# Linear attention in plain fp32 with heads in pairs and token columns sorted modulo four, and the second half's norm behind the first half's routing

## The chip, the cores and the metric

The kernel runs as one program on one core of a Trainium2 chip. Its engines run side by side, each through its own list of instructions, and meet at semaphores: TensorE (PE, with PEld for its loads of weights), VectorE (DVE), ScalarE (ACT), GpSimd (POOL) and SyncE (SP), which issues transfers. The metric is the device time of one execution in microseconds (us); the time before is the median of 3 runs.

## What is computed

The network has five layers over 32 x 64 x 16 x 16 inputs: a position code, a convolutional attention, a causal attention, a mixture of 16 experts with 2 for each token, a linear attention, and a second mixture. The last three work on 8192 tokens of 64 channels. The change is in the linear attention, whose reference is:

```python
def _L3_attn_ref(x, qkv_w, qkv_b, lunchbox, proj_w, proj_b):
    B, N, DIM, H, R = (8, 1024, 64, 8, 32)
    Bsz, Nseq, C = x.shape
    D, Rr = lunchbox.shape
    Hh = qkv_w.shape[1] // (2 * D)
    scale = max(D, Rr) ** (-0.5)
    h = x @ qkv_w + qkv_b
    h = jnp.transpose(h, (0, 2, 1)).reshape(Bsz, 2, Hh, D, Nseq)
    q, v = (h[:, 0], h[:, 1])
    attn = jnp.einsum('bhdn,dr->bhrd', q, lunchbox) * scale
    res = jnp.einsum('bhrd,bhdn->bhnd', attn, v)
    out = res.reshape(Bsz, Nseq, Hh * D) @ proj_w + proj_b
    return out
...
    t = t + _L3_attn_ref(_ln_t(t), L3_attn_qkv_w, L3_attn_qkv_b, L3_attn_lunchbox, L3_attn_proj_w, L3_attn_proj_b)
    t = t + _L3_ffn_ref(_ln_t(t), L3_ffn_gate_w, L3_ffn_gate_b, L3_ffn_w1, L3_ffn_w2, L3_ffn_w3)
```

Nothing couples q and v but sums: with the sum over the tokens of q, and the sum of lunchbox over its 32 columns, every value channel of a head and a batch gets one factor, the gain. What is left is (value + bias) x gain, and the projection of a reshaped result. The reshape takes `res` as (tokens, heads x 64) after an order in which head, token and channel are mixed: a row of the projection's input is eight neighbouring groups of 64 values, and with the values kept channel by channel the projection reads every fourth token column (and, below, two neighbours make the two halves of a pair).

## The kernel before

The program is written by hand, without a scheduler: each engine's list stands in a block of the stage, and its order there is the order in which it runs. `stage_linear` is the stage of the change. It splits the batches into two parts. Within a part the steps are, with the names of the code:

- The norm (`ln.part_vector`, L676 to L689 on VectorE, squares and roots on ScalarE) writes `l_xn`. TensorE transposes it (L1501), and ScalarE copies the result to `l_xT`, channels on the partitions and tokens along the row, four copies of 512 columns (L1601).
- `prepare` (VectorE, once, L1620 to L1630) builds the weights: `l_wv`, zero but for the two diagonal blocks of 64 x 64, and `l_pw`, the projection's weights split into a rounded part and the rest.
- `gains`: VectorE sums the tokens (L1635), TensorE multiplies by the q weights (L1510), VectorE finishes the gain.
- A part has four chunks k of 512 columns. For each of 8 heads `value` multiplies 512 columns by the 128-row block-diagonal weights in fp32 (TensorE, L1521), and VectorE makes (v + bias) x gain of it, `l_vg` (L1646). ScalarE rounds that to `l_vh` (L1586, the type fp32r, which TensorE multiplies in one pass), and VectorE subtracts to get the rest, `l_vl` (L1655).
- `project` multiplies both by the projection's weights, eight steps with two matmuls each (L1534), which read every fourth column. ScalarE adds the bias and writes `l_oT` (`out_rows`, L1594, 128 partitions x 256). `turn` transposes this back in eight steps (L1547), and VectorE adds it to X (`residual`, L1664, four additions of 256).
- TensorE runs these staggered: each step of its loop takes a value of chunk k+1, a projection of k and a turn of k-1.

Between the parts the first half of the second mixture is routed (`mix_next.route_vector` on VectorE, `route_tensor` and `route_scalar` on the others): norm, logits (L1061 on TensorE, read at L1239), the two best experts, the slot of each token (L1282). GpSimd then writes part 0's tokens to the slots by 64 indirect transfers (L1029). A callback runs on VectorE between the norm and the logits: `last_tokens` adds the last results of the first mixture (`combine`, L1358 and L1359) and makes the norm of part 1. During part 0 GpSimd fetches those results (L1041). After the stage all engines meet at a barrier (L1756), behind which the second mixture begins with VectorE's L676.

## Time and profile before

| what | value |
|---|---|
| median of 3 runs | 1080.63 us (1074.47 to 1080.84) |
| the profiled execution's own time | 1085.81 us |
| its span | 1084.0 us |
| mean granted clock of TensorE | 0.759 |
| `stage_linear`, part 0 of the attention | 521.9 to 616.2 us |
| routing between the parts | 616.2 to 674.7 us |
| part 1 of the attention | 674.7 to 754.6 us |
| barrier, then the second mixture | from 767.0 us |
| TensorE busy in these three stretches | 73.1, 18.8 and 69.6 us |
| VectorE busy in them | 65.8, 55.6 and 51.5 us |
| GpSimd busy in them | 64.9, 3.4 and 61.7 us |

The profiled execution is the one that the rows below come from; times in it count from the start of the span. A busy time says how long an engine had work, not whether the end waited for it: in the middle stretch VectorE is busy nearly throughout, in the two others TensorE.

### The profile page before, as it was taken

To read this page: it belongs to the slowest core of one execution; us is meant where nothing else is said; L and a number is where in the kernel's file an instruction comes from. 1 tells how busy PE (TensorE), PEld (TensorE's weight loads), DVE (VectorE), ACT (ScalarE), POOL (GpSimd) and SP (SyncE) were. 2 spreads that over 40 slices of the span, in tenths; PEclk is the share of its full clock that TensorE was granted. 3 is DMA by queue.
4 is the path that set the end of the run, shared out by engine and by line. 5 is a ranking of instruction groups with operands and counts; after the bars stand their busy time and mean duration, and the time that the engine had idled before them with its cause. 6 is when DMAs were issued, how large, how long until landed. Compare 5 with 4: busy or idle time off the path is not lost. (4 is left out here: it accounts for less than half of the span.)

```text
span 1084.0 us, 12320 instructions
## 1 busy us (share of the span) xinstructions
PE 589.3 (54%) x3397; PEld 478.5 (44%) x3397; DVE 699.6 (65%) x1125; ACT 406.8 (38%) x688; POOL 596.7 (55%) x559
## 2 busy tenths in 40 slices
PE   3887937040302785875299551996227875882000
PEld 3786935040301675775244241443227865882000
DVE  6377782959620885889777599764468874895111
ACT  1363234042201774774243231332317654771000
POOL 0143331504777777777577202777007777775775
PEclk9998967555655997998589855898559896996555
DMA  4003950001113897785711000111116975882211
GB/s 113 6 1 55 350 186 1 1 1 65 57 48 105 256 286 220 226 256 150 115 26 25 11 1 10 49 46 51 49 39 215 289 230 176 248 240 59 54 35 38
DMA packets 126199, 118.91 MB, mean 110 GB/s; under 512 B 24917, under 2 KB 111525, under 8 KB 126147
## 3 DMA queue, kind: packets, MB, share of 16 engines
q1 hardware_dynamic: 56104, 54.93, 16.6%
q10 hardware_dynamic: 53659, 38.16, 12.3%
q0 software_dynamic: 16384, 25.20, 8.6%
q8 instruction: 23, 0.38, 0.1%
q14 instruction: 29, 0.24, 0.1%
HBM read 42.73 MB, written 44.04 MB: 80 GB/s over the span
## 5 line engine op out<-in xcount | busy, mean ns | idle before, releaser
L1029 POOL DMA_INDIRECT blocks_x<-L_ffnmhl,L_ffnslot x192 | 201.1, 1047 | 160.6 <-DVE L_ffnslot L1282 103.0
L1041 POOL DMA_INDIRECT gy_last<-blocks_y,L_ffnslot x128 | 128.4, 1003 | 52.7 <-issue 38.4
L1041 POOL DMA_INDIRECT L_ffngy<-blocks_y,L_ffnslot x128 | 133.6, 1044 | 39.0 <-issue 39.0
L1082 PE MATMUL L_ffnps<-ident,L_ffnxb 128*128 128x128 f32 x384 | 66.8, 305 | 132.1 <-DMA L_ffnxb<-blocks_x 122.1
L1298 DVE TENSOR_TENSOR L_ffnwr<-L_ffnwb,L_ffnwr 128x640 fp32r<-128x640 f32 x96 | 78.6, 821 | 73.4 <-ACT L_ffnwr L1151 72.6
L1098 PE MATMUL L_ffnps<-L_ffnxt,L_ffnwr 128*128 128x256 f32 x768 | 120.0, 302 | 3.0 <-ACT L_ffngate L1167 2.7
L1029 POOL DMA_INDIRECT blocks_x<-L_ffnlhl,L_ffnslot x64 | 67.1, 1048 | 83.3 <-DVE L_ffnslot L1282 64.1
L1151 ACT CAST L_ffnwr<-L_ffnwb 128x640 fp32r<-128x640 f32 x96 | 69.8, 727 | 113.8 <-issue 88.3
L1082 PEld LDWEIGHTS L_ffnps<-ident,L_ffnxb 128*128 128x128 f32 x384 | 45.7, 154 | 142.4 <-issue 109.3
L1098 PEld LDWEIGHTS L_ffnps<-L_ffnxt,L_ffnwr 128*128 128x128 f32 x768 | 102.8, 200 | 4.3 <-issue 3.1
L1109 PE MATMUL L_ffnps<-L_ffnwr,L_ffnhlo 128*128 128x128 f32 x384 | 94.0, 283 | 0.0
L1109 PE MATMUL L_ffnps<-L_ffnwr,L_ffnhh 128*128 128x128 f32 x384 | 90.0, 270 | 6.3 <-DVE L_ffnhlo L1311 5.6
L1305 DVE TENSOR_TENSOR L_ffnhid<-L_ffngate,L_ffnps 128x512 f32<-128x512 f32 x96 | 65.5, 685 | 38.5 <-ACT L_ffngate L1167 38.0
L1109 PEld LDWEIGHTS L_ffnps<-L_ffnwr,L_ffnhh 128*128 128x128 f32 x384 | 76.1, 198 | 8.4 <-issue 6.8
L1586 ACT CAST l_vh<-l_vg 128x512 fp32r<-128x512 f32 x64 | 39.6, 619 | 98.2 <-DVE l_vg L1646 98.2
L1109 PEld LDWEIGHTS L_ffnps<-L_ffnwr,L_ffnhlo 128*128 128x128 f32 x384 | 76.1, 198 | 0.0
L1162 ACT CAST L_ffnxt<-L_ffnps 128x512 fp32r<-128x512 f32 x96 | 56.2, 586 | 49.4 <-PE L_ffnps L1082 41.4
L1521 PE MATMUL l_ps<-l_xT,l_wv 128*128 128x512 f32 x128 | 71.8, 655 | 1.2
L1055 PE MATMUL L_ffnps<-ident,L_ffnmhl 128*128 128x128 f32 x96 | 20.5, 395 | 90.9 <-DVE L_ffnmhl L1224 67.3
L1321 DVE TENSOR_REDUCE L_ffnyb<-L_ffnps 128x256 f32<-128x512 f32 x96 | 65.7, 684 | 3.3 <-PE L_ffnps L1109 3.0
L1646 DVE SCALAR_TENSOR_TENSOR l_vg<-l_ps,lw_bv,l_gain 128x512 f32<-128x512 f32 x64 | 48.0, 749 | 29.5 <-PE l_ps L1521 29.5
L1311 DVE TENSOR_TENSOR L_ffnhlo<-L_ffnhid,L_ffnhh 128x512 fp32r<-128x512 f32 x96 | 65.7, 685 | 0.4
(293 smaller groups left out, 1367.5 us busy)
## 6 DMA issues: line engine op xcount, KB each, us to landing
L_ffnwb<-WR SPq DMA_DIRECT2D x192, 160.0 KB
L_ffnxb<-blocks_x ACTq DMA_DIRECT2D x96, 256.0 KB
blocks_x<-zeros SPq DMA_DIRECT2D x2, 6144.0 KB, 29.7
blocks_y<-L_ffnyb ACTq DMA_DIRECT2D x96, 128.0 KB
WR<-in_L_ffn_w SPq DMA_DIRECT2D x10, 512.0 KB, 10.0
blocks_x<-L_ffnmhl,L_ffnslot POOLq DMA_INDIRECT x192, 2.2
Xc<-in_x SPq DMA_DIRECT2D x4, 512.0 KB, 7.7
L_ffngy<-blocks_y,L_ffnslot POOLq DMA_INDIRECT x128
```

Source lines behind the costliest of these rows:

```text
L1029: pool.indirect_dma_start(self.XD[part], bass.IndirectOffsetOnAxis(self.slot[:, part, k, t:t + 1], 0), self.HL[part][:, t].rearrange("p a ...
L1041: pool.indirect_dma_start(self.GY[part][:, k, t], None, self.YD[part], bass.IndirectOffsetOnAxis(self.slot[:, part, k, t:t + 1], 0)).then_ ...
L1082: ins = pe.transpose(ps[:, j % 2, s * P:(s + 1) * P], self.xb[:, j % 4, s], K["ident"][:])
L1098: ins = pe.matmul(ps[:, bank + j % 2, slots], self.wr[:, j % 4, k, b, c0:c0 + HID], x[:, slots], start=(k == 0), stop=(k == 1))
L1109: ins = pe.matmul(o, h[:, j % 2, s * P:(s + 1) * P], self.wr[:, j % 4, :, s * P // BS, 2 * HID:WC], start=(k == 0), stop=(k == 1))
L1151: act.copy(self.wr[:, j % 4, 0], self.wb[:, j % 4]).then_inc(self.w_hi, 1)
L1162: act.copy(self.xt[:, j % 2], ps[:, j % 2, :]).then_inc(self.xt_out, 1)
L1298: dve.tensor_tensor(self.wr[:, j % 4, 1], self.wb[:, j % 4], self.wr[:, j % 4, 0].bitcast(F32), ALU.subtract).then_inc(self.w_lo, 1)
L1305: dve.tensor_tensor(self.hid[:, j % 2], self.gate[:, j % 2], ps[:, 4 + j % 2, :], ALU.mult).then_inc(self.prod, 1)
L1311: dve.tensor_tensor(self.hlo[:, j % 2], self.hid[:, j % 2], self.hh[:, j % 2].bitcast(F32), ALU.subtract).then_inc(self.h_lo, 1)
L1321: dve.tensor_reduce(self.yb[:, j % 4].rearrange("p (s c) -> p s c", c=C), y, AX.X, ALU.add).then_inc(self.y_out, 1)
L1521: pe.matmul(ps[:, n % 2, :], wv[:, h].rearrange("p a c -> p (a c)"), xT[:, BC * (k % KP):BC * (k % KP + 1)].rearrange("p b n -> p (b n)"), ...
```

## The change

Heads are taken in pairs: two matmuls of 64 rows with the raw weights, one on partitions 0 to 63 and one on 64 to 127 of the same columns, into two banks, take the place of two of 128 rows with zeros in half of each. ScalarE sorts the columns of `l_xT` modulo four when it copies them out of PSUM, in two copies of 256 for one of 512. The split into `l_vh` and `l_vl` is gone: `l_vg` is kept for a whole chunk, and the projection is eight fp32 matmuls with zero-padded weights (`l_pwb`), which read runs of 32 columns. `turn` is a matmul by `l_twin`, two identities on top of each other, which adds the two halves, and gets two banks in turn. `residual` makes two additions of 512. The norm of part 1, with its transposes and copies, stands behind the whole routing of part 0; `combine` stays where it was. `load_linear` issues 18 transfers, not 10. The core of the diff:

```diff
-                def value(n):
-
-                    k, h = n // H3, n % H3
+                def value(k, h):
+
+                    n = k * HP + h
                     if n >= 2:
-                        pe.wait_ge(v_ev, n - 1)
-                    if k % KP == 0 and h < 2:
+                        pe.wait_ge(v_ev, 2 * (n - 1))
+                    if k % KP == 0 and h == 0:
                         pe.wait_ge(xt_ev, k + KP)
-                    pe.matmul(ps[:, n % 2, :], wv[:, h].rearrange("p a c -> p (a c)"),
-                              xT[:, BC * (k % KP):BC * (k % KP + 1)].rearrange("p b n -> p (b n)"), start=True, stop=True
-                              ).then_inc(v_mm, 1)
+                    for par in range(2):
+                        rows = slice(par * C, (par + 1) * C)
+                        pe.matmul(ps[:, n % 2 * 2 + par, :], wraw[rows, 1, h].rearrange("p a c -> p (a c)"),
+                                  xT[rows, BC * (k % KP):BC * (k % KP + 1)].rearrange("p b n -> p (b n)"),
+                                  start=True, stop=True).then_inc(v_mm, 1)
...
-                        pe.wait_ge(vl_done, k * H3 + (half + 1) * H3 // 2)
-                    for part, v in enumerate((vh, vl)):
-                        v = v[:, k % 2].rearrange("p h n -> p (h n)")
-                        ins = pe.matmul(ps[:, 3 + 2 * (k % 2) + half, :], pw[:, jj].rearrange("p a c -> p (a c)"),
-                                        v[:, half * 2048 + jj:(half + 1) * 2048:4],
-                                        start=(jj == 0 and part == 0), stop=(jj == 3 and part == 1))
...
+                        pe.wait_ge(v_ev, 2 * HP * (k + 1))
+                    ins = pe.matmul(ps[:, 4 + k % 2, :], pwb[:, step].rearrange("p a c -> p (a c)"),
+                                    vg[:, k % 2, par].rearrange("p h (b j m) -> p (h b) j m", j=4, m=32)[:, :, jj],
+                                    start=(step == 0), stop=(step == H3 - 1))
...
                         pe.wait_ge(o_ev, 4 * (k + 1))
-                        if k >= 1:
-                            pe.wait_ge(t_ev, 2 * k)
-                    ins = pe.transpose(ps[:, (7, 2)[b // 2], step % 4 * P:(step % 4 + 1) * P],
-                                       oT[:, k % 2, b, par].rearrange("p h m -> p (h m)"), K["ident"][:])
+                        if k >= 2:
+                            pe.wait_ge(t_ev, 2 * (k - 1))
+                    ins = pe.matmul(ps[:, 6 + k % 2, step * C:(step + 1) * C],
+                                    oT[:, k % 2, b, par].rearrange("p a h m -> p (a h m)"), twin[:], start=True, stop=True)
...
                         for step in range(H3):
-                            if k + 1 < (part + 1) * KP:
-                                value((k + 1) * H3 + step)
+                            if k + 1 < (part + 1) * KP and step % 2 == 0:
+                                value(k + 1, step // 2)
...
-                        mix_next.route_tensor(pe, 0, next_tokens)
+                        mix_next.route_tensor(pe, 0)
+                        next_tokens()
...
-                        act.copy(xT[:, 4 * (k % KP):4 * (k % KP) + 4].rearrange("p b n -> p (b n)"), ps[:, k % 2, :]).then_inc(xt_ev, 1)
+                        for u in range(2):
+                            ins = act.copy(xT[:, 4 * (k % KP) + 2 * u:4 * (k % KP) + 2 * u + 2].rearrange("p b (j m) -> p b j m", j=4),
+                                           ps[:, k % 2, 2 * u * P:2 * (u + 1) * P].rearrange("p (b m j) -> p b j m", b=2, j=4))
+                        ins.then_inc(xt_ev, 1)
...
+                    for u in range(2):
+                        x = X[:, 2 * k + u].rearrange("p a (b c) -> p b a c", b=2)
+                        t = ps[:, 6 + k % 2, u * 4 * C:(u + 1) * 4 * C].rearrange("p (b a c) -> p b a c", b=2, a=2)
+                        dve.tensor_tensor(x, x, t, ALU.add).then_inc(t_ev, 1)
+
+                def last_rows():
                     mix.combine(dve, then, PARTS - 1)
-                    ln.part_vector(dve, then, 1)
...
-                        mix_next.route_vector(dve, then, 0, last_tokens)
+                        mix_next.route_vector(dve, then, 0, last_rows)
+                        ln.part_vector(dve, then, 1)
```

TensorE's list at the first turn of the loop, where chunk 2's first value stands ahead of chunk 1's first projection. Before:

```order
L1521 MATMUL l_ps<-l_xT,l_wv 128x512
L1534 MATMUL l_ps<-l_vh,l_pw 128x512
L1534 MATMUL l_ps<-l_vl,l_pw 128x512
L1547 MATMUL l_ps<-ident,l_oT 128x128
L1521 MATMUL l_ps<-l_xT,l_wv 128x512
```

And now:

```order
L1522 MATMUL l_ps<-l_xT,lw_wraw 128x512 x2
L1533 MATMUL l_ps<-l_vg,l_pwb 128x512
L1546 MATMUL l_ps<-l_twin,l_oT 128x64
L1533 MATMUL l_ps<-l_vg,l_pwb 128x512
L1546 MATMUL l_ps<-l_twin,l_oT 128x64
```

Two values, the pair of 64 rows each, now stand side by side, and the next pair follows after two projections and two turns; a projection is one matmul and not two.

VectorE's list between the parts, from the last addition of `combine` on. Before, the norm of part 1 (`l_s`, `l_xn`) stands between it and the reading of the logits (L1239), and the sums (L1635) follow the routing's last cast (L1290):

```order
L1359 TENSOR_TENSOR X<-X,gy_last 128x512
L676 TENSOR_REDUCE l_s<-X 128x16
L677 TENSOR_SCALAR l_s<-l_s 128x16
...
L689 TENSOR_TENSOR l_xn<-l_xT,l_r 128x8x64 x2
L1239 TENSOR_TENSOR l_vg<-l_ps,L_ffngb 128x512
...
L1290 CAST L_ffnowner<-L_ffnlownf 128x48
L1635 TENSOR_REDUCE l_sx<-l_xT 128x16
```

And now, where the lines of the routing have numbers lower by one and the sums are L1629:

```order
L1358 TENSOR_TENSOR X<-X,gy_last 128x512
L1238 TENSOR_TENSOR l_vg<-l_ps,L_ffngb 128x512
...
L1289 CAST L_ffnowner<-L_ffnlownf 128x48
L676 TENSOR_REDUCE l_s<-X 128x16
L677 TENSOR_SCALAR l_s<-l_s 128x16
...
L689 TENSOR_TENSOR l_xn<-l_xT,l_r 128x8x64 x2
L1629 TENSOR_REDUCE l_sx<-l_xT 128x16
```

The norm has moved as a block from ahead of the logits to behind the routing's last cast, directly ahead of the sums.

## Rows read from the trace of the kernel before

**Rows 1.** Windows: us, busy time and count of each engine, clock, DMA share, GB/s.
```profile
542.50:547.90 5.40, 5.40 (x8) 2.20 (x9) 2.68 (x5) 1.24 (x2) 3.88 (x6) 0.50 0.14 24
555.00:587.00 32.00, 30.24 (x74) 13.22 (x72) 24.90 (x40) 14.11 (x26) 24.69 (x25) 1.00 0.13 25
612.80:614.70 1.90, 1.77 (x8) 1.41 (x8) 0.04 (x1) 0.00 (x0) 0.00 (x0) 0.56 0.00 0
```

**Rows 2.** Timeline of TensorE, part 0: start, busy us, instruction, count, [idle before <-releaser].
```profile
539.05 3.57 PE L1510 MATMUL l_ps<-l_sx,l_wq 128*128 128x16 f32 x16 [4.19 <-DVE l_sx L1635]
542.46 12.48 PE L1521 MATMUL l_ps<-l_xT,l_wv 128*128 128x512 f32 x18
554.37 1.02 PE L1534 MATMUL l_ps<-l_vh,l_pw 128*128 128x512 f32 x1
...
555.68 1.04 PE L1521 MATMUL l_ps<-l_xT,l_wv 128*128 128x512 f32 x2
...
557.46 1.04 PE L1521 MATMUL l_ps<-l_xT,l_wv 128*128 128x512 f32 x2
...
569.92 0.29 PE L1547 MATMUL l_ps<-ident,l_oT 128*128 128x128 f32 x1
...
571.81 0.29 PE L1547 MATMUL l_ps<-ident,l_oT 128*128 128x128 f32 x1
...
587.31 0.30 PE L1547 MATMUL l_ps<-ident,l_oT 128*128 128x128 f32 x1 [2.08 <-DVE X L1664]
...
604.63 0.29 PE L1547 MATMUL l_ps<-ident,l_oT 128*128 128x128 f32 x1
...
605.67 0.29 PE L1547 MATMUL l_ps<-ident,l_oT 128*128 128x128 f32 x1
...
612.85 1.77 PE L1547 MATMUL l_ps<-ident,l_oT 128*128 128x128 f32 x8 [1.72 <-DVE X L1664]
```

**Rows 3.** Timeline of VectorE, from the stage's start to the second mixture's.
```profile
521.89 1.22 DVE L676 TENSOR_REDUCE l_s<-X 128x16 f32<-128x1024 f32 x1 [2.16 <-PEq L1756]
...
532.83 0.91 DVE L1620 MEMSET l_wv<- 128x1024 f32 x1 [0.16 <-issue]
...
614.66 1.54 DVE L1664 TENSOR_TENSOR X<-X,l_ps 128x256 f32<-128x256 f32 x4 [1.96 <-PE l_ps L1547]
...
640.86 1.22 DVE L676 TENSOR_REDUCE l_s<-X 128x16 f32<-128x1024 f32 x1
...
651.52 0.68 DVE L1239 TENSOR_TENSOR l_vg<-l_ps,L_ffngb 128x512 f32<-128x512 f32 x1
...
670.20 0.18 DVE L1282 CAST L_ffnslot<-L_ffnlslotf 128x32 int32<-128x32 f32 x1
...
674.72 2.28 DVE L1635 TENSOR_REDUCE l_sx<-l_xT 128x16 f32<-128x2048 f32 x1
...
767.04 1.22 DVE L676 TENSOR_REDUCE L_ffns<-X 128x16 f32<-128x1024 f32 x1 [12.44 <-PEq L1756]
```

**Rows 4.** Timeline of TensorE between the parts: the last logits.
```profile
638.50 3.58 PE L1061 MATMUL l_ps<-L_ffngwr,l_vh 128*128 128x32 f32 x16
```

**Rows 5.** Timeline of GpSimd: the last of the stage's 64 scatters.
```profile
755.98 0.96 POOL L1029 DMA_INDIRECT blocks_x<-L_ffnlhl,L_ffnslot  x1 [0.30 <-issue]
```

**Rows 6.** Timeline of ScalarE in part 0: the token copies and two output rows.
```profile
534.24 1.25 ACT L1601 COPY l_xT<-l_ps 128x512 f32<-128x512 f32 x2 [0.41 <-PE l_ps L1501]
...
601.18 0.83 ACT L1594 ACTIVATE l_oT<-l_ps,lw_pbias 128x256 f32<-128x256 f32 x2
```

**Rows 7.** The page's groups: count | busy us, mean ns | idle before, releaser.
```profile
L1646 DVE SCALAR_TENSOR_TENSOR l_vg<-l_ps,lw_bv,l_gain 128x512 f32<-128x512 f32 x64 | 48.0, 749 | 29.5 <-PE l_ps L1521 29.5
```

**Rows 8.** Timeline of TensorE in the first stage, at a change of the tile's shape.
```profile
16.38 0.42 PE L180 MATMUL n_ps<-ident,n_w 128*128 128x128 f32 x1
16.73 4.43 PE L182 MATMUL n_ps<-n_taps,n_selx 25*80 25x8 f32 x32
```

**Rows 9.** Waits of SP, 138 to 225 us: total us, times, longest us.
```profile
SPq L768 <- PEq L768: 56.8, 1, 56.8
```

More of the change, by code:

```diff
@@ L789, in _ @@
                                  ).then_inc(loaded, 16)
-                load_linear(sp, A, LW, later, (zeroed, 3))
+                load_linear(sp, A, LW, later)
             @block.gpsimd
@@ L1508, in sums @@
                     pe.wait_ge(sx_ready, part + 1)
-                    for h in range(H3):
-                        ins = pe.matmul(ps[:, 2, h * BP:(h + 1) * BP], wq[:, h].rearrange("p a c -> p (a c)"),
+                    for h in range(HP):
+                        ins = pe.matmul(ps[:, 7, h * BP:(h + 1) * BP], wraw[:, 0, h].rearrange("p a c -> p (a c)"),
                                         sx[:, part * BP:(part + 1) * BP], start=True, stop=True)
                     ins.then_inc(g_mm, 1)
-                def value(n):
-                    k, h = n // H3, n % H3
+                def value(k, h):
+                    n = k * HP + h
@@ L1605, in _ @@
                     for k in range(part * KP, (part + 1) * KP):
-                        for h in range(H3):
-                            high(k, h)
-                            if k % KP and h in (3, 7):
-                                out_rows(k - 1, h // 4)
-                    for half in range(2):
-                        out_rows((part + 1) * KP - 1, half)
+                        out_rows(k)
                     if part == 0:
-                        mix_next.route_scalar(act, 0, lambda: tokens(1))
+                        mix_next.route_scalar(act, 0)
+                        tokens(1)
             @block.vector
@@ L1619, in prepare @@
                 def prepare():
-                    then(dve.memset(wv[:], 0.0))
+                    dve.memset(oT[:], 0.0).then_inc(w_ready, 1)
+                    then(dve.memset(pwb[:], 0.0))
                     for k in range(2):
                         rows = slice(k * C, (k + 1) * C)
-                        dve.tensor_copy(wv[rows, :, k, :], wraw[rows, H3:2 * H3, :]).then_inc(w_ready, 1)
-                    dve.tensor_copy(wq[:], wraw[:, 0:H3, :].unsqueeze(2).to_broadcast([P, H3, 2, C])).then_inc(w_ready, 1)
-                    then(dve.tensor_copy(pw[:, :, 0, :], praw[:]))
-                    dve.tensor_tensor(pw[:, :, 1, :], praw[:], pw[:, :, 0, :].bitcast(F32), ALU.subtract).then_inc(w_ready, 1)
+                        dve.tensor_copy(pwb[rows, :, k, :], praw[rows]).then_inc(w_ready, 1)
+                    dve.tensor_tensor(twin[:], K["ident"][:, 0:C], K["ident"][:, C:P], ALU.add).then_inc(w_ready, 1)
                     then(dve.tensor_reduce(ls[:], lb[:], AX.X, ALU.add))
@@ L1652, in low, with value @@
-                def low(n):
-                    dve.wait_ge(vh_done, n + 1)
-                    dve.tensor_tensor(vl[:, n // H3 % 2, n % H3], vg[:, n % 4], vh[:, n // H3 % 2, n % H3].bitcast(F32),
-                                      ALU.subtract).then_inc(vl_done, 1)
+                def value(k, h):
+                    n = k * HP + h
+                    if k >= 2 and h == 0:
+                        dve.wait_ge(o_mm, k - 1)
+                    for par in range(2):
+                        dve.wait_ge(v_mm, 2 * n + par + 1)
+                        dve.scalar_tensor_tensor(
+                            out=vg[:, k % 2, par, h].rearrange("p (b n) -> p b n", b=BC),
+                            in0=ps[:, n % 2 * 2 + par, :].rearrange("p (b n) -> p b n", b=BC), scalar=bv[:, h:h + 1],
+                            in1=gain[:, h, BC * k:BC * (k + 1)].unsqueeze(2).to_broadcast([P, BC, P]),
+                            op0=ALU.add, op1=ALU.mult).then_inc(v_ev, 1)
@@ L1658, in residual @@
                 def residual(k):
                     dve.wait_ge(t_mm, k + 1)
-                    for half in range(2):
-                        for u in range(2):
-                            x = X[:, 2 * k + u].rearrange("p a (b c) -> p a b c", b=2)
-                            t = ps[:, (7, 2)[u], :].rearrange("p (b a h c) -> p h a b c", b=2, a=2, h=2)[:, half]
-                            ins = dve.tensor_tensor(x, x, t, ALU.add)
-                            if half:
-                                ins.then_inc(t_ev, 1)
-                        if not half:
-                            then(ins)
@@ L1680, in _ @@
                         mix_next.split_gate(dve)
-                        mix_next.route_vector(dve, then, 0, last_tokens)
+                        mix_next.route_vector(dve, then, 0, last_rows)
+                        ln.part_vector(dve, then, 1)
                     gains(part)
-                    value(part * KP * H3)
-                    for n in range(part * KP * H3, (part + 1) * KP * H3):
-                        if (n + 1) % (KP * H3):
-                            value(n + 1)
-                        low(n)
-                        k = n // H3
-                        if n % H3 == H3 - 1 and k % KP >= 2:
+                    for k in range(part * KP, (part + 1) * KP):
+                        for h in range(HP):
+                            value(k, h)
+                        if k % KP >= 2:
                             residual(k - 2)
```

94 lines of the change are left out of this document (40 added, 54 removed).

## The prediction

> **What bounds the kernel now.** I read the stages first and then, inside the linear attention and the routing between its two parts, the timelines of the engines one by one. Only one stretch is changed, from 521.9 us to where the second mixture starts.
>
> Each part of the attention is a TensorE chain. In [rows 2] the first value matmul starts at 542.46, the first projection at 554.37, the first turn at 569.92, and the last eight turns at 612.85. The reader is to see the beat: 1.78 us a step from 555.68 to 557.46, and 1.89 with a turn. So a turn in the loop is 0.11. A step without value is 1.04 (604.63 to 605.67); less the turn, the two projections take 0.93, and the value matmul has 1.78 - 0.93 = 0.85. That is two passes of about 0.43. VectorE stops this chain where a turn needs the banks that the residual still reads, 2.08 us at 587.31.
>
> Between the parts VectorE works without a break [rows 3]: first the norm of the routing, then the combine, the attention's own norm of part 1 (640.86 to 651.52, 10.66 us), and only then the logits, which TensorE had ready at 638.50 + 3.58 = 642.08 [rows 4]. The slots come out at 670.20 and start 64 scatters on GpSimd, the last of which ends at 755.98 + 0.96 = 756.94 [rows 5], 86.7 us later. The attention itself ends earlier, at 767.04 - 12.44 = 754.60. **The last scatter therefore sets when mixture 2 starts**: VectorE goes on at 767.04, 10.1 us after it. Where the scatters don't end last, the nearest restart row shows 2.16 us after VectorE (521.89, [rows 3]).
>
> **Part 1: the norm moved.** The logits are read at 642.3 (TensorE's end and a hand-off) where it was 651.52: 9.2 us. Slots, scatters and their end move by the same 9.2, to 747.7; plus 10.1, the scatters allow a restart at 757.8. On the other path the routing ends 9.2 earlier (674.72 to 665.5), and then come the norm, 10.66, and what it used to hide: transposes and copies to the channel-major tokens. In part 0 the norm was done when the preparation began, at 532.83, and the last copy at 534.24 + 1.25 = 535.49 [rows 6], 2.7 later. ScalarE now writes two pieces of 256 for one of 512, 0.83 by the output rows at 601.18 for 0.62, on each of the last two chunks, so I take 3.4. So sums of part 1 begin at 665.5 + 10.7 + 3.4 = 679.6 rather than 674.72, 4.9 later. TensorE's transposes and ScalarE's copies move with it on their queues; no indirect transfer lies behind them.
>
> **Part 2: the attention of one part.** I call D the time by which part 0's attention ends earlier than 616.20 (614.66 + 1.54, [rows 3]).
> - Start: the sums need half the instructions, of the 16 in 3.57 us at 539.05: -1.8. The preparation clears three 1024-wide pieces and not one (0.91 each, [rows 3]), and drops copies and a split of nearly that size: +0.7. Values start at 541.4.
> - Values: eight 128-row matmuls become eight of 64 rows, in pairs. The nearest row is the pass of 0.43; four of them one after the other give 1.72 a pair. The granted clock is 0.50 (1.2 GHz) from 542.5 to 547.9 and 1.00 (2.4 GHz) from 555 [rows 1]; 5.4 us at half speed add 2.7. Five pairs stand ahead of the first projection: 541.4 + 8.6 + 2.7 = 552.7.
> - Projection: eight fp32 matmuls at 0.86, 6.9 a chunk, against 8 x 0.93 = 7.4. Chunk 0 needs 6.9 and three more pairs, 5.2: done at 564.8. ScalarE's four output rows (4 x 0.42 [rows 6] and a hand-off, 1.9) fit beside the next pair and projection, 2.6; first turn at 567.4.
> - Turn: two passes for one, 0.22. A whole chunk is 6.9 + 6.9 + 1.8 = 15.5, to 582.9 (587.31 before). The next lacks one pair and has a new wait of 1.0, ScalarE's 1.9 against one projection of 0.86: 597.7. Then seven projections, eight turns and ScalarE's 1.9: 9.7, to 607.4 (612.85 before).
> - Tail: the last turns run after a stall at a clock of 0.56 [rows 1], 8 in 1.77 us; 16 passes take 3.4. Two residual additions of 512 are 2 x 0.75 by the value operation's row [rows 7], 1.5. End 612.4. **D = 3.8.**
>
> At no cost: VectorE's subtractions and ScalarE's casts go, but they lay beside TensorE; per chunk VectorE now has 10 x 0.75 = 7.5 us under TensorE's 15.5, which is also why the waits for the residual go. If TensorE got twice as fast there, VectorE would be next. SP's queue gets eight more issues; behind the ten of before it waits 56.8 us for the end of the causal attention [rows 9], and the weights are used at 539. Without that gap each issue would delay the next stage's first loads by its own length.
>
> **The sum.** Scatters allow 757.8 - D. The attention, shortened twice and without preparation in part 1, allows 754.60 + 4.9 - 0.7 + 2.2 - 2D = 761.0 - 2D. With D = 3.8: 754.0 and 753.4. The restart moves from 767.04 to 754.0, 13.0 us; what follows shifts whole. The profiled execution, 1085.81 us, would be 1072.8. It is 5.2 above the median of the runs, and from 1080.63 I forecast **1067**.
>
> The pair is the unknown. From below, perfect overlap gives 0.86. From above, the row where the tile changes starts its matmul 0.35 after the one before [rows 8]. A pass of 128 columns takes 1.77/8 = 0.22 at the slower clock and 0.11 in the loop [rows 2], so 0.13 to 0.24 are extra, twice for each of the 11 pairs that lie between projections: 2.9 to 5.3 us. Then D = 0.9 to -1.5, restart 759.2 to 764.0 by the attention, time 1072.8 to 1077.6. I take no extra, as the stream of 128-row passes with new weights shows no gap, and keep both ends. The Trainium skill says, in "TensorEngine Tiling (Array Packing)", Tiling Modes, that changing the tiling mode drains the engine: a rule against this change. By it the sum would be 1072.8 or more; the row agrees in sign and cannot say how much of its extra is a first load of weights.
>
> **The rivals.**
> 1. *The two halves of a pair run beside each other.* The second pass of the lower half streams while the first of the upper does; they use different rows and banks, as the code shows. A pair is then 3 x 0.43 = 1.29, with two changes at the lower price 1.55. VectorE limits the first pairs to 2 x 0.75, so I give all five together 2.2. D = 3.8 + 2.2 + 11 x 0.17 = 7.9 with changes, 3.8 + 16 x 0.43 = 10.7 without: restart 749.9 or 747.1 by the scatters, time 1063.5 or 1060.7. For it: nothing in rows and banks conflicts. Against: no row shows two such passes side by side. The Trainium skill states, in "TensorE: Matmul & The Clock Gate", Part 3, that weight loads and matmuls of different row groups overlap; no run here shows it yet.
> 2. *Pairs are slower than one after the other (the other side).* If the engine empties at each tile and a pass then waits for its weights, the price is that of passes limited by their weights: 3.57/16 = 0.22 at half clock [rows 2], on four passes a pair. Pair 2.60, D = 3.8 - 16 x 0.88 = -10.3; the attention counts twice and restarts mixture 2 at 781.6: 1095. It decides from a pair of 2.15 on (761.0 - 2D = 767.04, D = -3.0). At half that price it breaks even. Against: in the loop loads lie under passes.
> 3. *The attention gains nothing*: new waits for ScalarE, or a later rise of the clock, eat the 3.8. D = 0, the norm alone: restart 761.0, 1074.6. Here the change does only half of what it says.
>
> **How the numbers follow.** Chances: one after the other 0.44 (two thirds of it without the extra, 1066 to 1069; one third 1070 to 1077), overlap 0.38 (1060 to 1065), slower pairs 0.09 (1080 to 1095), nothing gained 0.09 (1074 to 1076). The range 1058 to 1078 holds the first, the second and the last, with the bounds of the pair; it leaves out the slower pairs and some tails. One per cent, about what a measurement can tell here, is 1069.8: faster takes the overlap and the larger share of the forecast, 0.66; within 1% the dearer changes, the third rival and the mild end of the second, 0.26; slower the rest, 0.08.
>
> **What would show it.** After: the logits' first addition starts right behind the combine, at about 642 minus D, and the norm behind the owner cast. The steady beat of two projections, two turns and a pair: 1.72 + 0.44 + 1.72 = 3.9 (forecast), 3.4 to 3.7 (overlap), 4.1 to 4.4 (changes paid), 4.8 (slower pairs). A value's start to start of 0.43 for all four passes supports the forecast; 0.86 for three intervals contradicts it. The last scatter should end near 744, and mixture 2 start 10 us behind. I am wrong if the clock stays at half in the loop (every term but the scatters doubles), if VectorE waits ahead of the logits, or if the restart is not tied to the last scatter.

## The result and the profile after

The changed kernel takes **1048.09 us**, against 1080.63 before: a ratio of 0.971 (95% interval 0.9683 to 0.9737), 32.5 us less. The forecast was 1067 with a range of 1058 to 1078, so the direction was right, the size missed by 19 us, and the time lies below the range. The profiled execution took 1046.02 us, with a span of 1044.2; it lies 2.1 below its median, where that of before lay 5.2 above. Differences between these two traces therefore hold about 7 us that the medians don't have, and I read the stage, not the span. The stage runs from VectorE's first instruction of the linear attention to the restart, the start of the second mixture behind the barrier.

TensorE in the loop of part 0, as [rows 2] for before: start, busy us, instruction, count.

```profile
558.03 1.13 PE L1522 MATMUL l_ps<-l_xT,lw_wraw 64*128 64x512 f32 x4
559.09 1.12 PE L1533 MATMUL l_ps<-l_vg,l_pwb 128*128 128x512 f32 x2
560.05 0.33 PE L1546 MATMUL l_ps<-l_twin,l_oT 128*128 128x64 f32 x2
560.22 1.08 PE L1533 MATMUL l_ps<-l_vg,l_pwb 128*128 128x512 f32 x2
561.13 0.33 PE L1546 MATMUL l_ps<-l_twin,l_oT 128*128 128x64 f32 x2
561.39 0.70 PE L1522 MATMUL l_ps<-l_xT,lw_wraw 64*128 64x512 f32 x2
...
592.87 2.00 PE L1546 MATMUL l_ps<-l_twin,l_oT 128*128 128x64 f32 x16 [1.61 <-ACT l_oT L1591]
```

The beat, one round of TensorE's loop with a pair, two projections and two turns, is 561.39 - 558.03 = 3.36, where the forecast had 3.9 and the rival of overlap 3.4 to 3.7. The pair's four passes are through in 1.06 (558.03 to 559.09); one after the other they would need 1.72. In the trace the first passes of the two halves start at 558.03 and 558.04, the second ones at 558.56 and 558.57: the halves run wholly beside each other. The last line shows the new wait for ScalarE, and a tail (the last chunk's turns) of 2.00 us where I had taken 3.4. The window of that tail has a clock of 1.00 (the third figure from the end), where [rows 1] had 0.56:

```profile
592.80:595.00 2.20, 2.00 (x16) 1.86 (x16) 0.09 (x1) 0.02 (x1) 1.69 (x2) 1.00 0.16 30
```

VectorE, the rows that answer to [rows 3], and GpSimd's last scatter, as [rows 5]:

```profile
515.38 1.22 DVE L676 TENSOR_REDUCE l_s<-X 128x16 f32<-128x1024 f32 x1 [1.56 <-PEq L1736]
...
594.91 0.75 DVE L1652 TENSOR_TENSOR X<-X,l_ps 128x256 f32<-128x256 f32 x2 [2.85 <-PE l_ps L1546]
...
621.64 0.69 DVE L1238 TENSOR_TENSOR l_vg<-l_ps,L_ffngb 128x512 f32<-128x512 f32 x1 [1.35 <-PE l_ps L1060]
...
640.32 0.18 DVE L1281 CAST L_ffnslot<-L_ffnlslotf 128x32 int32<-128x32 f32 x1
...
644.84 1.21 DVE L676 TENSOR_REDUCE l_s<-X 128x16 f32<-128x1024 f32 x1
...
658.98 2.29 DVE L1629 TENSOR_REDUCE l_sx<-l_xT 128x16 f32<-128x2048 f32 x1 [3.34 <-ACT l_xT L1599]
...
722.39 0.75 DVE L1652 TENSOR_TENSOR X<-X,l_ps 128x256 f32<-128x256 f32 x2 [2.99 <-PE l_ps L1546]
733.93 1.22 DVE L676 TENSOR_REDUCE L_ffns<-X 128x16 f32<-128x1024 f32 x1 [10.79 <-PEq L1736]
```

```profile
722.88 0.96 POOL L1028 DMA_INDIRECT blocks_x<-L_ffnlhl,L_ffnslot  x1 [0.30 <-issue]
```

Counted from the stage's own start, part 0 ends at 80.3 us (595.66 - 515.38) and not 94.3: D, the time by which it ends earlier, is 14.0, not 3.8. The logits are read 26.0 us after that (35.3 before), the slots come 44.7 after (54.0 before), the norm follows behind the cast, and the sums of part 1 wait 3.34 for ScalarE's copies. The last scatter ends at 722.88 + 0.96 = 723.84, VectorE goes on 10.1 later. The stage is 218.6 us long and was 245.2: **26.6 us less**. The table carries the same readings for all kernels that follow, in us from the start of the linear attention's stage; "outside" is the span less the stage. Each ratio is taken against runs of before beside that kernel, whose medians lie between 1080.63 and 1083.78, so where the two differ the ratio tells more than the difference of two medians.

| kernel | median us | ratio to before | part 0 ends | scatters start, after part 0 | 64 scatters | last scatter ends | part 1 ends | mixture 2 starts | outside |
|---|---|---|---|---|---|---|---|---|---|
| before | 1080.63 | 1 | 94.3 | 54.5 | 86.3 | 235.1 | 232.7 | 245.2 | 838.8 |
| changed | 1048.09 | 0.971 | 80.3 | 45.1 | 83.1 | 208.5 | 207.8 | 218.6 | 825.7 |
| e1, norm alone | 1070.75 | 0.9915 | 95.1 | 45.5 | 87.7 | 228.3 | 238.7 | 239.6 | 831.3 |
| e2, norm put back | 1057.83 | 0.9795 | 79.7 | 54.5 | 82.4 | 216.6 | 202.3 | 226.6 | 834.0 |
| e3, full rows | 1057.47 | 0.9805 | 89.1 | 43.8 | 83.1 | 216.0 | 222.9 | 226.0 | 826.1 |
| e4, pairs split | 1071.71 | 0.9917 | 94.8 | 43.8 | 83.1 | 221.6 | 235.2 | 236.1 | 835.7 |
| e5, before and idle matmuls | 1076.93 | 0.9966 | 94.7 | 54.5 | 86.1 | 235.3 | 233.6 | 245.4 | 831.8 |
| e6, changed and idle matmuls | 1046.48 | 0.9683 | 80.0 | 43.8 | 83.1 | 207.0 | 206.5 | 217.0 | 822.4 |
| e7, subtraction added | 1061.87 (one run) | | 87.4 | 43.8 | 86.3 | 217.4 | 221.1 | 227.5 | 832.5 |
| e8, scatters split | 1041.35 | 0.9605 | 80.2 | 45.1 | 52.6 (of 40) | 177.9 | 207.9 | 208.8 | 835.7 |
| e9, tuned | 1045.78 | 0.9661 | 78.1 | 45.1 | 83.1 | 206.3 | 204.8 | 216.4 | 829.7 |
| e10, all together | 1030.75 | 0.9515 | 78.1 | 43.9 | 52.6 (of 40) | 174.5 | 201.4 | 202.3 | 826.2 |

The last column spans 822 to 839 us though none but e5, e6, e8 and e10 change anything there: one execution differs from another by several us in the other stages. That is why the stage is read from the traces and the sum from the medians. In all twelve traces the restart is the later of two moments, the last scatter's end plus 10.1 us or the attention's end plus 0.9.

### The profile page after: what moved, and what is told of

The parts are those of the page before. It is cut to its first block and busy times, and to the rows that moved or that the text cites. A ratio compares the mean times of both kernels' runs of the same rounds, so it can differ in the third digit from the quotient of the medians.

```text
span 1044.2 us, 12173 instructions
## 1 busy us (share of the span) xinstructions
PE 556.8 (53%) x3445; PEld 457.3 (44%) x3445; DVE 653.5 (63%) x1044; ACT 368.2 (35%) x632; POOL 586.8 (56%) x558
## 5 line engine op out<-in xcount | busy, mean ns | idle before, releaser
L1040 POOL DMA_INDIRECT gy_last<-blocks_y,L_ffnslot x128 | 126.0, 984 | 54.8 <-issue 38.4
L1040 POOL DMA_INDIRECT L_ffngy<-blocks_y,L_ffnslot x128 | 130.2, 1017 | 39.0 <-issue 39.0
L1081 PEld LDWEIGHTS L_ffnps<-ident,L_ffnxb 128*128 128x128 f32 x384 | 45.5, 153 | 137.6 <-issue 110.7
L1028 POOL DMA_INDIRECT blocks_x<-L_ffnlhl,L_ffnslot x64 | 63.9, 998 | 62.7 <-DVE L_ffnslot L1281 43.5
L1641 DVE SCALAR_TENSOR_TENSOR l_vg<-l_ps,lw_bv,l_gain 128x512 f32<-128x512 f32 x64 | 44.7, 746 | 41.2 <-PE l_ps L1522 41.2
L1533 PE MATMUL l_ps<-l_vg,l_pwb 128*128 128x512 f32 x128 | 68.3, 626 | 0.5 <-DVE l_vg L1641 0.5
L1054 PE MATMUL L_ffnps<-ident,L_ffnmhl 128*128 128x128 f32 x96 | 17.2, 344 | 89.0 <-DVE L_ffnmhl L1223 64.8
L1172 ACT CAST L_ffnhh<-L_ffnhid 128x512 fp32r<-128x512 f32 x96 | 59.5, 620 | 3.0 <-PE L_ffnps L1108 1.7
## 6 DMA issues: line engine op xcount, KB each, us to landing
WR<-in_L_ffn_w SPq DMA_DIRECT2D x10, 512.0 KB, 10.2
```

Of the source, the lines that this page charges most:

```text
L1028: pool.indirect_dma_start(self.XD[part], bass.IndirectOffsetOnAxis(self.slot[:, part, k, t:t + 1], 0), self.HL[part][:, t].rearrange("p a ...
L1040: pool.indirect_dma_start(self.GY[part][:, k, t], None, self.YD[part], bass.IndirectOffsetOnAxis(self.slot[:, part, k, t:t + 1], 0)).then_ ...
L1081: ins = pe.transpose(ps[:, j % 2, s * P:(s + 1) * P], self.xb[:, j % 4, s], K["ident"][:])
L1172: act.copy(self.hh[:, j % 2], self.hid[:, j % 2]).then_inc(self.h_hi, 1)
L1533: ins = pe.matmul(ps[:, 4 + k % 2, :], pwb[:, step].rearrange("p a c -> p (a c)"), vg[:, k % 2, par].rearrange("p h (b j m) -> p (h b) j m ...
```

## The experiments

Theory A at this point: the halves of a pair run wholly beside each other, which shortens each part by what a pair one after the other was over-priced; the moved norm gives the slots about 9 us; the last scatter sets the restart. The rivals: the short beat comes from the end of the split into high and low, or the moved norm gave most.

### e1: the norm moved, and nothing else

```diff
                     mix.combine(dve, then, PARTS - 1)
-                    ln.part_vector(dve, then, 1)
...
                         mix_next.route_vector(dve, then, 0, last_tokens)
+                        ln.part_vector(dve, then, 1)
```

and the transposes and copies behind the routing in the same way.

> The kernel before, with one edit: the norm of part 1, its transposes and its copies stand behind the first half's routing. Theory A (the moved norm is the smaller part; the pairs gave the rest): slots 9.2 us earlier, sums of part 1 about 4.4 later, the attention ends last and mixture 2 starts about 5.8 us earlier than in the kernel before: 1075. Rival B (the moved norm gave most of the 32 us, since the attention's beat hardly matters behind the scatters): 1050 to 1058. Rival C (the norm exposed costs what the slots gain): 1080.

Measured: 1070.75, ratio 0.9915 (0.9881 to 0.9949). In the trace the stage is 239.6 long, 5.6 less than before; A had 5.8. Rivals B and C fall. VectorE at the end of the stage:

```profile
757.35 1.54 DVE L1666 TENSOR_TENSOR X<-X,l_ps 128x256 f32<-128x256 f32 x4 [1.25 <-PE l_ps L1547]
759.79 1.22 DVE L676 TENSOR_REDUCE L_ffns<-X 128x16 f32<-128x1024 f32 x1 [0.91 <-PEq L1758]
```

Here the attention ends last, and the second mixture starts 0.9 us behind it; the scatters had ended 10.4 us earlier, at 228.3 against 238.7. So the two ways to the restart are: last scatter + 10.1, or end of the attention + 0.9. I had taken 2.2 for the second. What the 10.1 consist of, no run here shows. The median lies 4.3 under what the stage explains (1080.6 - 5.6 = 1075.0), which the interval just reaches; e5 and e6 come back to that.

### e2: the norm put back, in the changed kernel

```diff
                     mix.combine(dve, then, PARTS - 1)
+                    ln.part_vector(dve, then, 1)
...
                         mix_next.route_vector(dve, then, 0, last_rows)
-                        ln.part_vector(dve, then, 1)
```

with the transposes and copies inside the routing again.

> The changed kernel, with the norm of part 1 put back between the combine and the logits. Theory A: the last scatter still sets the restart and comes 9.3 us later, since VectorE again makes 10.7 us of norm ahead of the logits: 1057. Rival B (the moved norm gave most): 1070 or more. Rival C (with the short attention the exposed norm costs as much as the slots gain): 1048 to 1051.

Measured: 1057.83, ratio 0.9795 (0.9735 to 0.9854), 9.7 above the changed kernel; A had 9.3. The scatters start 54.5 us after part 0, as before, and the restart comes 8.1 us later than in the changed kernel (226.6 against 218.6). With the norm ahead of the logits the attention is done at 202.3, 14 us before the last scatter. The moved norm is worth 8 to 10 us here and 5.6 us alone: in e1 the long attention, with the norm now ahead of its part 1, ends last and takes the rest.

### e3: all 128 rows for each value matmul

```diff
-                        pe.matmul(ps[:, n % 2 * 2 + par, :], wraw[rows, 1, h].rearrange("p a c -> p (a c)"),
-                                  xT[rows, BC * (k % KP):BC * (k % KP + 1)].rearrange("p b n -> p (b n)"),
+                        pe.matmul(ps[:, n % 2 * 2 + par, :], wz[:, par, h],
+                                  xT[:, BC * (k % KP):BC * (k % KP + 1)].rearrange("p b n -> p (b n)"),
```

> The changed kernel, with each value matmul over all 128 rows: the same 512 columns and output, weights zero in the other half (they are made by ScalarE while VectorE is in the norm). Theory A (two halves run wholly beside each other): a pair takes 1.72 us and not 1.06, the beat of two projections, two turns and a pair 4.0 and not 3.37, each part about 10 us longer, the attention ends last and counts twice less the 8 us that it stood ahead: about 1060. Rival B (the beat is short because the split into high and low is gone, the halves gain nothing): beat 3.4, 1048.

Measured: 1057.47, ratio 0.9805 (0.9742 to 0.9868), 9.4 above the changed kernel. TensorE in the loop:

```profile
564.90 1.94 PE L1522 MATMUL l_ps<-l_xT,l_wz 128*128 128x512 f32 x4
566.67 1.02 PE L1533 MATMUL l_ps<-l_vg,l_pwb 128*128 128x512 f32 x2
567.53 0.33 PE L1546 MATMUL l_ps<-l_twin,l_oT 128*128 128x64 f32 x2
567.70 1.08 PE L1533 MATMUL l_ps<-l_vg,l_pwb 128*128 128x512 f32 x2
568.62 0.33 PE L1546 MATMUL l_ps<-l_twin,l_oT 128*128 128x64 f32 x2
568.78 0.65 PE L1522 MATMUL l_ps<-l_xT,l_wz 128*128 128x512 f32 x1
```

The four passes now take 1.77, the beat 3.88: the forecast's beat to a hundredth, though by errors that cancel, as a turn adds less than its 0.22 and the pair and the projections take a little more. Rival B falls. Part 0 ends at 89.1, so without any overlap D is 5.2, near the 3.8 that I had worked out for that case. The halves alone are 8.8 us in part 0. Of these, 0.4 are the tail, which takes 2.42 here behind the same wait:

```profile
603.45 2.42 PE L1546 MATMUL l_ps<-l_twin,l_oT 128*128 128x64 f32 x16 [1.61 <-ACT l_oT L1591]
```

The restart moves by 7.5 us only: it is set by the scatters again (216.0 + 10.1), and not by the attention counted twice, as I had expected. The scatters see the 8.8 once, less 1.3, as VectorE did not have to wait for the logits in this trace (43.8 after part 0 against 45.1).

### e4: a projection between the halves of a pair

```diff
-                            if k + 1 < (part + 1) * KP and step % 2 == 0:
-                                value(k + 1, step // 2)
+                            if k + 1 < (part + 1) * KP:
+                                value(k + 1, step // 2, (step % 2,))
```

> The changed kernel, with a projection between the two halves of each pair in the loop (same instructions, other order; the pairs ahead of the first projection stay together). Theory A (the halves overlap only side by side, and each change of the tile costs 0.1 us): a pair with two projections and two turns takes 1.72 + 0.4 + 1.9 + 0.3 = 4.3 us, 11 pairs make a part 10 us longer: 1060 to 1062. Against the run with 128 rows it tells the price of a change apart: 0.1 each makes its beat 0.3 to 0.4 longer. Rival B (the order does not matter, the engine finds the halves by itself over a projection): beat 3.4, 1048.

Measured: 1071.71, ratio 0.9917 (0.9888 to 0.9945). Same instructions, 23.6 us more, and rival B falls. TensorE:

```profile
570.40 1.12 PE L1522 MATMUL l_ps<-l_xT,lw_wraw 64*128 64x512 f32 x2
571.45 1.13 PE L1533 MATMUL l_ps<-l_vg,l_pwb 128*128 128x512 f32 x2
572.41 0.33 PE L1546 MATMUL l_ps<-l_twin,l_oT 128*128 128x64 f32 x2
572.68 1.12 PE L1522 MATMUL l_ps<-l_xT,lw_wraw 64*128 64x512 f32 x2
573.73 1.13 PE L1533 MATMUL l_ps<-l_vg,l_pwb 128*128 128x512 f32 x2
574.69 0.33 PE L1546 MATMUL l_ps<-l_twin,l_oT 128*128 128x64 f32 x2
574.95 0.69 PE L1522 MATMUL l_ps<-l_xT,lw_wraw 64*128 64x512 f32 x1
```

One half by itself takes 1.05 (570.40 to 571.45), as long as two side by side in the changed kernel. The beat is 574.95 - 570.40 = 4.55. From the three beats the price of a change of the tile, from 64 rows to 128 or back, can be had: e3 has none and 3.88; e4 has as many passes, none side by side, and four changes, so (4.55 - 3.88) / 4 = 0.17 each. The changed kernel has two changes, 0.34, and its beat is 3.36, so the overlap saves 3.88 + 0.34 - 3.36 = 0.86, a whole half. My expectation of 0.1 a change was too low (it gave 4.3); the 0.13 to 0.24 from [rows 8] in the prediction had it. In this kernel part 0 ends at 94.8, as late as before, and the attention (235.2 + 0.9) sets the restart: the stage is 236.1 long where the norm alone (e1) has 239.6, and the times of the two are within 1 us of each other. The stage explains 17.6 of the 23.6 us; about 4 of the rest are the second mixture's logits, which are read 25.6 us after its start in this trace and 21.3 in the changed kernel's. The next two runs are about these.

### e5 and e6: idle matmuls ahead of the second mixture's logits

```diff
+        if self.L == "L3_ffn" and part == 1:
+            for _ in range(10):
+                pe.matmul(ps[:, 7, :], K["ident"][:], K["reset"][:], start=True, stop=True)
```

in `route_tensor`, once in the kernel before (e5) and once in the changed one (e6). The stage explains 26.6 of the 32.5 us; this is about the rest.

> The kernel before, with ten idle fp32 matmuls of 512 columns (their result is never read) ahead of the second mixture's logits, while VectorE is in the norm and TensorE has nothing to do. The changed kernel gained about 6 us more than its stage shows; in the profiles the logits of the second mixture were read 25.7 us after its start before and 21.3 after. Theory A (the 6 us are these logits at half clock in most executions of the kernel before): read at about 20.5, time 1081 less 5: 1076. Rival B (the 6 us came from somewhere else or are chance): the time of the kernel before, 1079 to 1082.

> The same ten idle matmuls in the changed kernel. Theory A (its logits run at the full clock anyhow after some 3 us): 1 us, 1047. Rival B (both kernels have the slow logits about equally often): 1043 to 1045.

Measured: e5 1076.93, ratio 0.9966 (0.9931 to 1.0001), 5.0 less than the runs of before beside it (1081.94); e6 1046.48, 1.6 less than the changed kernel. Both medians are where A put them, but the interval of e5 touches 1 and that of e6 (0.9638 to 0.9728) holds its rival B too, so this is likely and not sure. The rows of before, of the changed kernel and of e5, the windows of TensorE's logits first (their last figures are the clock, the DMA share and GB/s), then VectorE's reading of them:

```profile
778.80:792.70 13.90, 13.82 (x64) 12.99 (x64) 1.19 (x2) 5.98 (x9) 0.00 (x0) 0.50 0.00 0
```

```profile
745.70:755.20 9.50, 9.19 (x64) 8.43 (x64) 1.18 (x2) 5.61 (x9) 0.00 (x0) 0.81 0.00 0
```

```profile
792.69 0.69 DVE L1239 TENSOR_TENSOR L_ffnmlg<-L_ffnps,L_ffngb 128x512 f32<-128x512 f32 x1 [12.71 <-PE L_ffnps L1061]
```

```profile
755.18 0.69 DVE L1238 TENSOR_TENSOR L_ffnmlg<-L_ffnps,L_ffngb 128x512 f32<-128x512 f32 x1 [8.32 <-PE L_ffnps L1060]
```

```profile
788.89 0.69 DVE L1242 TENSOR_TENSOR L_ffnmlg<-L_ffnps,L_ffngb 128x512 f32<-128x512 f32 x1 [7.08 <-PE L_ffnps L1064]
```

The same 64 instructions take 13.9 us at a clock of 0.50 and 9.5 at a mean of 0.81, where it rises on the way; VectorE waits 12.71, 8.32 and, with the idle matmuls, 7.08 us for them. In e5 their clock is 1.00:

```profile
781.00:789.00 8.00, 7.38 (x63) 6.67 (x61) 0.92 (x2) 5.49 (x9) 0.00 (x0) 1.00 0.00 0
```

From the second mixture's start the logits are read at 25.7, 21.3 and 20.0 us. The medians less the stage fit this: 835 to 836 us for before and e4, whose traces read these logits at 25.6 to 25.7; 832.6 for e8 with 23.7; 828 to 832 for the others with 20.0 to 21.6 (e7, with its one run, left out). The first mixture, which no edit before e10 touches, shows 20.9 to 25.7 over these traces, so the clock of such a short burst differs from execution to execution, and this is part of why "outside" differs so. Why the second mixture's logits ran at the lower level throughout in the traces of before and e4 and not in the others is not shown, and there is one trace of each kernel.

### e7: a subtraction behind each value operation

The remaining part of the stage's 26.6 is 64 scatters that take 83.1 us and not 86.3. The work that went from VectorE is the subtraction; here it comes back, into a tile without readers.

```diff
+                        dve.wait_ge(v_ev, 2 * n + par + 1)
+                        dve.tensor_tensor(spare[:, par], vg[:, k % 2, par, h], vg[:, k % 2, par, h], ALU.subtract)
```

> The changed kernel, with a subtraction of 512 columns on VectorE behind each of its 64 value operations, into a tile that nobody reads (as many as the kernel before has). Theory A (VectorE's writes beside the indirect transfers slow GpSimd's issue): the 64 scatters take 86 to 88 us and not 83.1, the 64 fetches 84 and not 81.3; VectorE stays under TensorE's beat. Rival B (the scatters' 3 us are chance, or ScalarE's casts): 82 to 83.5 and 81.3.

Measured, one run: 1061.87. GpSimd's first and last scatter:

```profile
652.93 1.67 POOL L1028 DMA_INDIRECT blocks_x<-L_ffnlhl,L_ffnslot  x1 [44.87 <-DVE L_ffnslot L1281]
...
738.21 0.97 POOL L1028 DMA_INDIRECT blocks_x<-L_ffnlhl,L_ffnslot  x1 [0.30 <-issue]
```

They take 739.18 - 652.93 = 86.3 us, the fetches 85.7: A. All kernels with the subtraction have 86 to 88 (before, e1, e5, e7), all others with 64 scatters 82.4 to 83.1. ScalarE's casts are still gone in e7, so they are not the cause. "At no cost" in the prediction was wrong by that: the subtractions lay beside TensorE, but they held up GpSimd, whose chain sets the restart. What I did not expect is that part 0 also grows, from 80.3 to 87.4, so that VectorE did not stay under TensorE's beat everywhere. The windows of TensorE in the first 20 us of e7's values, and of the changed kernel's from its first value on:

```profile
541.60:551.60 10.00, 8.00 (x19) 2.22 (x19) 8.02 (x14) 0.00 (x0) 7.87 (x8) 0.50 0.14 26
551.60:561.60 10.00, 9.30 (x16) 2.86 (x16) 7.45 (x12) 0.00 (x0) 7.56 (x9) 0.58 0.12 23
```

```profile
535.20:542.50 7.30, 6.75 (x17) 2.29 (x17) 4.75 (x9) 0.00 (x0) 5.47 (x7) 0.60 0.17 28
542.50:549.00 6.50, 6.30 (x18) 2.24 (x20) 4.00 (x6) 0.00 (x0) 4.98 (x6) 1.00 0.12 25
```

From the third on, each pair ahead of the first projection now waits 0.6 to 0.7 us for VectorE, and the clock is 0.50 and 0.58 over these 20 us, where the changed kernel has 0.60 over the first 7.3 and 1.00 behind them. The first turn stands 48.2 us after the stage's start and not 41.3, so nearly all of the 7.1 arise ahead of it. In the loop the beat is 574.68 - 571.32 = 3.36 again:

```profile
571.32 1.13 PE L1523 MATMUL l_ps<-l_xT,lw_wraw 64*128 64x512 f32 x4
...
574.68 0.70 PE L1523 MATMUL l_ps<-l_xT,lw_wraw 64*128 64x512 f32 x2
```

So part of what the halves gain needs VectorE free of the subtraction ahead of the first projection. How much of it the kernel before's own order would have cost is not shown: there a subtraction stood one value behind, while in e7 it waits for the value operation just ahead of it.

### e8: a third of the scatters moved into the second mixture

```diff
-                mix_next.scatter(pool, 0)
+                mix_next.scatter(pool, 0, 0, 40)
...
+                if first:
+                    mix.scatter(pool, 0, 40)
```

> The changed kernel, with the last 24 of part 0's 64 scatters issued at the head of the second mixture and not in the attention's stage (their token tile then lives longer, and two small tiles of the mixture lie in another one). Theory A (the last scatter sets the restart, 10.1 us behind itself; the attention would allow it 0.9 behind its own end, and GpSimd has room for 24 scatters ahead of its next): restart 208.7 us after the stage's start and not 218.6, time 10 less: 1038. Rival B (the 10 us are the barrier's own and come back whoever ends last, or part 1's scatters start later): 1046 to 1049.

Measured: 1041.35, ratio 0.9605 (0.9547 to 0.9662), 6.7 under the changed kernel. VectorE at the restart, and GpSimd around it:

```profile
731.42 0.75 DVE L1659 TENSOR_TENSOR X<-X,l_ps 128x256 f32<-128x256 f32 x2 [3.18 <-PE l_ps L1553]
733.07 1.22 DVE L676 TENSOR_REDUCE L_ffns<-X 128x16 f32<-128x1024 f32 x1 [0.90 <-PEq L1743]
```

```profile
701.22 0.97 POOL L1031 DMA_INDIRECT blocks_x<-L_hl,L_ffnslot  x1 [0.30 <-issue]
733.79 0.97 POOL L1031 DMA_INDIRECT blocks_x<-L_hl,L_ffnslot  x1 [31.60 <-POOLq L1743]
```

The restart comes 0.9 us behind the attention, 208.8 us after the stage's start; A had 208.7. The last scatter set it, and its 10 us were in the way. The median is 6.7 lower, the ratios (0.9605 against 0.9710, each to its own runs of before) put it at 11 us; four runs spread over 1034 to 1046, so the size is open to several us and A's 10 lies inside.

### e9 and e10: what the readings suggest

e9 has three edits of the attention: two pairs side by side in every fourth step, the zeroed weights made behind the sums, half of the last chunk's output rows on VectorE. e10 adds e8's scatters and the idle matmuls ahead of every routing's logits.

```diff
-                            if k + 1 < (part + 1) * KP and step % 2 == 0:
-                                value(k + 1, step // 2)
+                            if k + 1 < (part + 1) * KP and step % 4 == 0:
+                                value(k + 1, step // 2)
+                                value(k + 1, step // 2 + 1)
```

> The changed kernel, with three edits of the attention: two pairs side by side in every fourth step (half as many changes of the tile), the projection's and the turn's weights prepared behind the sums and not ahead of them, and half of the last chunk's output rows on VectorE. Theory A (a change of the tile costs 0.2, the preparation delays the sums by about 1.5, the last rows wait 0.8): a group of two pairs, four projections and four turns takes 6.74 - 0.45 = 6.3; part 0 ends 4.5 us earlier, and the scatters with it: 1043.5. Rival B (changes cost nothing beside the overlap, as the rule of overlapping weight loads would have it): group 6.7, 1046.

> All together: the three edits, the 24 scatters moved into the second mixture, and the ten idle matmuls ahead of the logits of every routing. With the scatters off the end, the attention sets the restart and counts twice: 209 - 2 x 4.2 = 200.5 us for the stage. Logits at about 20 us in both parts of the first mixture (21 to 25.7 in the profiles so far) and in the second: 3 to 5 us in sum over the first, 2 in the second. Theory A: 1041.4 - 8.4 - 6 = about 1027. Rival B (what is gained comes back as later weights or experts): 1036 or more.

e9: 1045.78, ratio 0.9661 (0.9606 to 0.9717). The first turns of two groups and their ends, on TensorE:

```profile
564.94 1.99 PE L1521 MATMUL l_ps<-l_xT,lw_wraw 64*128 64x512 f32 x8
566.86 1.13 PE L1534 MATMUL l_ps<-l_vg,l_pwb 128*128 128x512 f32 x2
...
571.33 1.99 PE L1521 MATMUL l_ps<-l_xT,lw_wraw 64*128 64x512 f32 x8
...
595.55 2.00 PE L1547 MATMUL l_ps<-l_twin,l_oT 128*128 128x64 f32 x16 [1.77 <-DVE l_oT L1630]
```

A group takes 571.33 - 564.94 = 6.39 against 6.72 for two beats of the changed kernel: two changes fewer, 0.33 less, which fits e4's 0.17 each. Rival B's 6.7 is out. The sums start 1.7 us earlier (14.0 against 15.7). But part 0 ends only 2.2 us earlier and not 4.5: the last row is now VectorE's and the tail waits 1.77 where it waited 1.61, and by the first turn the 1.7 are all but gone (41.2 us after the stage's start against 41.3). Six pairs and not five now stand ahead of the first projection, and TensorE waits 0.83 us there, as VectorE makes the moved weights ahead of its first value operation. As a whole e9 is not told apart from the changed kernel by its time.

e10: **1030.75, ratio 0.9515 (0.9451 to 0.9579)**, the fastest here, 17 us under the changed kernel and 50 under before. The expectation was 1027; rival B's 1036 lies outside the interval. The stage takes 202.3, near the 200.5; the logits of the first mixture are read at 20.0 and 21.3 us, of the second at 20.1.

## Why the prediction was wrong, step by step

- **What bounds: held.** The last scatter set the restart, with 10.1 us behind it (10.09 after). Where the attention is the later of the two ways, as in e1 and e8, the restart follows it at 0.9 us and not at the 2.2 that I took from the row at 521.89.
- **The norm moved: held.** Logits 26.0 us after part 0 (26.1 worked out), scatters 9.3 earlier, sums of part 1 63.3 after part 0 (63.4 worked out).
- **The pair: the step that failed.** I priced two halves one after the other at 1.72, with no extra for a change of the tile. They take 1.06, and about 1.25 of the beat with the changes on both sides (3.36 less the 2.11 that e3's beat of 3.88 holds beside its pair's 1.77). The rival of overlap had the mechanism and stopped half-way: it let only the second pass of one half lie over the first of the other (1.29 without changes). The passes start in twos. Its price was 0.43 too high, and the bound of 0.86 that I had named stayed out of the range, though I wrote that the range holds the bounds of the pair. The Trainium skill's rule that matmuls of different row groups overlap ("TensorE: Matmul & The Clock Gate", Part 3) agrees with this trace, starts 0.01 us apart; its rule that a change of the tiling mode drains the engine ("TensorEngine Tiling (Array Packing)", Tiling Modes) agrees in that each change costs time, 0.17 us. The first outweighs the second by 0.86 to 0.34 in each beat.
- **Smaller terms of the attention: the tail too dear.** Up to the last turns e3, the case without overlap, is 0.3 us later than worked out (85.8 us after the stage's start against 85.5). Its gain of 1.4 comes behind them. The two residual additions are of 256 columns and not 512, as the rows show, and take 0.75 together and not 1.5. The tail takes 2.4 in e3 and 2.0 in the changed kernel, not 3.4; behind the same wait of 1.61 it had a clock of 0.79 and of 1.00, so the size of this term varies. With the overlap D is 14.0 and the sum reads 757.8 - 14.0 = 743.8, a gain of 23.2.
- **"At no cost": wrong.** The subtractions held up the scatters by 3.2 us (e7). With rounding that makes the 26.6 of the stage: 9.3 + 14.0 + 3.2. With a subtraction back, part 0 also ends 7.1 later, so the D of 14.0 needs both the overlap and a VectorE that keeps up with it; the 8.8 of e3 and the 7.1 of e7 share a piece and don't add up.
- **What follows "shifts whole": wrong by about 6.** The medians differ by 32.5 (interval about 28 to 34), the stage by 26.6. The second mixture's logits ran at half clock in the profile before and not in the one after, 4.4 us; e5 points the same way, but its interval touches 1, so the cause of this part stays open.
- **The other rivals.** Slower pairs and a gain of nothing are out. The kernel with the pairs split (e4) comes near what the third rival described, and the changed kernel isn't it.

The sum before rounding was 1067.6, 19.5 us above the measured time. The attention makes 10.2 of these, the scatters beside the subtractions a little over 3, and what follows the stage about 6. With the measured D and nothing else changed the sum would have read 1057.4, just under the range's lower end of 1058, and the row that set the pair's lower bound, 0.86, was there. The rest of the miss, about 9 us, comes from two terms that I had put at nothing.

## What to carry to other kernels

In this kernel two fp32 matmuls on different halves of the rows cost one where they stand side by side in the list; with a projection of 128 rows and a turn between them they cost two, and each change of the tile adds about 0.17 us, so group them. Where a queue of small transfers sets the end of a stage, look at what its own restart costs (10.1 us here against 0.9) and whether its tail can be issued in the next stage. Work that is "hidden" on VectorE may still slow the engine beside it: look for the chain of that engine before calling it free.

## What the runs showed of the hardware

- The passes of two 64-row matmuls start within 0.01 us of each other and both halves take the time of one (1.06 for the pair in the changed kernel, 1.05 for one half alone in e4, 1.77 for the same columns over all 128 rows in e3).
- A subtraction of 128 x 512 on VectorE beside GpSimd's indirect transfers: 64 of these take 86 to 88 us with 32 subtractions in each part (before, e1, e5, e7) and 82.4 to 83.1 without.
- The next stage starts at the later of two moments, 10.1 us after the end of GpSimd's last indirect transfer of the stage or 0.9 us after VectorE's last instruction (all twelve traces).
- A burst of 64 short matmuls behind an idle stretch ran at 0.50 of the clock throughout (13.9 us, before) in one execution and rose on the way (9.5 us, changed) in another; with ten matmuls ahead of it, while the engine was idle anyway, it ran at 1.00 (e5).
- With gaps of 0.6 to 0.7 us between pairs the granted clock was 0.50 and 0.58 over two stretches of 10 us (e7); in the changed kernel it was 0.60 over the first 7.3 us of the values and 1.00 over the next 6.5.
